# Second router of a macaron layer: unread 512-column matmuls on TensorE, and waits for constants moved to their first use

**Trace summary.** The page is one execution under the profiler, slowest core; times in us unless marked ns, Lnnn a source line. Parts: engine busy times, 40 slices in busy tenths (PEclk is TensorE's granted clock), DMA queues, the critical chain, the costliest instruction groups (busy, mean ns, idle before and its releaser), DMA issues. The chain is left out here.

```text
span 3177.4 us, 87879 instructions
## 1 busy us (share of the span) xinstructions
PE 2652.4 (83%) x26873; PEld 2238.9 (70%) x27049; DVE 1780.7 (56%) x5194; ACT 1695.5 (53%) x4264; POOL 1349.3 (42%) x1543
## 2 busy tenths in 40 slices
PE   4429999999994884888888888849866999999998
PEld 4428999999983553666666666636645999999997
DVE  7653333333332776999999999955662333333332
ACT  4324444444442656999999999942212444444443
POOL 6864444444443442222222222203663444444444
PEclk9999999999997997999999999975667999999999
DMA  8412333333332785444444444413422333333332
GB/s 272 164 42 42 49 49 49 50 47 50 48 50 66 190 197 102 95 87 87 87 93 92 92 91 90 93 64 127 162 87 31 49 49 49 50 47 50 47 50 45
DMA packets 412342, 260.47 MB, mean 82 GB/s; under 512 B 277719, under 2 KB 379736, under 8 KB 411994
## 3 DMA queue, kind: packets, MB, share of 16 engines
q0 software_dynamic: 75136, 116.98, 19.6%
q1 hardware_dynamic: 337114, 142.35, 18.4%
HBM read 168.56 MB, written 98.97 MB: 84 GB/s over the span
## 5 line engine op out<-in xcount | busy, mean ns | idle before, releaser
L1135 DVE SCALAR_TENSOR_TENSOR ffn_hT<-ffn_psH,ffn_hT 128x512 f16<-128x512 f32 x544 | 376.4, 692 | 1014.2 <-ACT ffn_hT L1097 1014.2
L1041 PE MATMUL ffn_psH<-ffn_xT,const_w 128*128 128x256 f16 x6528 | 739.9, 274 | 2.7 <-DVE ffn_xT L1128 1.6
L1055 PE MATMUL ffn_psY<-const_w,ffn_hT 128*128 x6528 | 734.9, 273 | 0.0
L1041 PEld LDWEIGHTS ffn_psH<-ffn_xT,const_w 128*128 x6528 | 640.9, 98 | 80.0 <-issue 3.6
L1055 PEld LDWEIGHTS ffn_psY<-const_w,ffn_hT 128*128 128x128 f16 x6528 | 638.7, 98 | 72.4
L1773 ACT ACTIVATE att_prob<-att_psS,att_shift 128x192 f32<-128x192 f32 (+1 forms) x2048 | 593.0, 397 | 16.6 <-DVE att_shift L1802 16.6
L1720 PE MATMUL att_psT<-const_ident,att_prob 128*128 128x128 f32 x2048 | 328.8, 283 | 148.4 <-DVE att_probT L1809 132.4
L1097 ACT ACTIVATE ffn_hT<-ffn_psH 128x512 f16<-128x512 f32 x544 | 324.7, 597 | 239.1 <-PE ffn_psH L1041 239.1
L1108 ACT ACTIVATE ffn_y<-ffn_psY,ffn_entry 128x256 f32<-128x256 f32 x272 | 114.0, 470 | 624.5 <-PE ffn_psY L1055 624.5
L1720 PEld LDWEIGHTS att_psT<-const_ident,att_prob 128*128 128x128 f32 x2048 | 214.6, 140 | 228.9 <-DVE att_probT L1809 164.8
L1809 DVE TENSOR_TENSOR att_probT<-att_psT,att_probT 128x512 f16<-128x512 f32 x512 | 352.2, 688 | 9.1 <-ACT att_probT L1763 1.1
(11 more groups left out here) (176 smaller groups left out, 3620.0 us busy)
## 6 DMA issues: line engine op xcount, KB each, us to landing
att_k<-scratch_ks SPq DMA_DIRECT2D x192, 96.0 KB
att_v<-scratch_vs POOLq DMA_DIRECT2D x128, 136.0 KB, 2.8
att_v<-scratch_vs POOLq DMA_DIRECT2D x64, 272.0 KB, 4.8
route_w<-in_L_ffn_W SPq DMA_DIRECT2D x16, 1024.0 KB, 6.5
att_q<-scratch_qs SPq DMA_DIRECT2D x768, 16.0 KB, 2.1
scratch_vs<-qkv_vrow SPq DMA_DIRECT2D x16, 544.0 KB, 4.5
route_x<-in_L_attn_hidden_states SPq DMA_DIRECT2D x16, 512.0 KB, 7.2
scratch_acc<-in_L_attn_hidden_states SPq DMA_DIRECT2D x16, 512.0 KB, 7.7
```

The source lines that it names most:

```text
L1041: ins = pe.matmul(psH[f2][:, f * SLOTS:(f + 1) * SLOTS], w1[:, wh, k * FFN + col:k * FFN + col + P], xT[b][xh][:, k, :], start=(k == 0 and ...
L1055: ins = pe.matmul(psY[b][:, h * D:(h + 1) * D], hT[b][hh][:, f, h * P:(h + 1) * P], w2[:, wh, f * D:(f + 1) * D], start=(f == 0 and (wh, h ...
L1135: dve.scalar_tensor_tensor(hT[b][1][:, 2 * f2:2 * f2 + 2, :].rearrange("p f n -> p (f n)"), psH[f2][:, :], 0.0, hT[b][0][:, 2 * f2:2 * f2 ...
```

**Starting point.**

| quantity | value |
|---|---|
| time, median of 3 | 3166.12 us (3164.28 to 3172.39) |
| the profiled execution's own time | 3178.91 us |
| span of the profile | 3177.4 us |
| busy PE, DVE, ACT, POOL, whole span | 83%, 56%, 53%, 42% |
| mean granted TensorE clock, whole span | 0.947 of full |
| router 2 in the span | about 2104 to 2400 us |
| 2104 to 2108 us, granted clock | 0.55 |
| 2200 to 2240 us, busy of 40 us: PE, DVE, ACT, POOL | 35.73, 27.03, 11.65, 25.61 |
| 2200 to 2240 us, granted clock | 0.67 |
| 2440 to 2480 us (feed-forward 2), busy PE and granted clock | 40.00 of 40, 1.00 |

**Reference program.**

```python
def ffn(x, Wr, W1, W2):                       # 8 experts, the best 2 of each token
    xf = x.reshape(t, D)
    probs = softmax(xf @ Wr, axis=-1)
    topk_probs, topk_experts = top_k(probs, 2)
    for e in range(8):                        # at most cap tokens for one expert
        gate = sum(where(topk_experts == e, topk_probs, 0.0), axis=-1)
        vals, idx = top_k(where(any(topk_experts == e), gate, -inf), cap)
        h = relu(xf[idx] @ W1[e]) @ W2[e]
        y = y.at[idx].add(where(isfinite(vals), vals, 0.0)[:, None] * h)
    return y

x = x + 0.5 * ffn(layernorm(x), Wr, W1, W2)
x = x + attention(layernorm(x))               # ends with: out @ Wout + bout
x = x + 0.5 * ffn(layernorm(x), Wr, W1, W2)
```

**Change tried.** In router 2 alone, PE issues matmuls of 512 columns (weights and columns both taken from the first expert's W1, which has been in on-chip memory since router 1) into PSUM banks that the kernel overwrites later without reading these results: 40 as the phase begins, ahead of the first transposes, and 8 ahead of the transposes of each of the 16 groups. In the turn of a group, the wait for the copies of the group before comes ahead of the 8 matmuls, and the wait for the normalised tokens behind them. In both routers the wait for Wr moves from the start of PE's work to the first score; in router 2 the waits for Wout's low half and for POOL's constants move to the first project.

```diff
+STIR_FIRST, STIR = 40, 8
...
         @block.tensor
         def _(pe):
-            pe.wait_ge(wr_in, 16)
             if first_time:
                 pe.wait_ge(const_set, CONST_LINKS)
-            else:
-                pe.wait_ge(start, 4)
-                pe.wait_ge(wout_lo, 1)
-
             def turn_attention(g):
...
             def project(g):
+                if g == 0:
+                    pe.wait_ge(start, 4)
+                    pe.wait_ge(wout_lo, 1)
                 pe.wait_ge(at_lo, g + 1)
...
+            def stir(out, times):
+
+                for _ in range(times):
+                    pe.matmul(out, c["w1"][:, 0, 0, 0:P], c["w1"][:, 0, 0, 0:GTOK], start=True, stop=True)
+
             def turn(g):
-                pe.wait_ge(xn_ready, g + 1)
                 if g > 0:
                     pe.wait_ge(kept0, g)
                     pe.wait_ge(kept1, g)
+                if not first_time:
+                    stir(psT[0][:, :], STIR)
+                pe.wait_ge(xn_ready, g + 1)
                 for j in range(GROUP):
...
             def score(g):
+                if g == 0:
+                    pe.wait_ge(wr_in, 16)
                 pe.wait_ge(kept0, g + 1)
...
             def step(g):
+                if not first_time and g == -4:
+                    stir(psA[0][:, :], STIR_FIRST)
                 if not first_time and exists(g + 4):
                     turn_attention(g + 4)
```

**Estimate beforehand.** The prediction took router 2 to be bound by a slow-clocked PE while POOL waits. About 27 us from 16 groups and some 3 us at the start made about 30 us less: 3136 us, range 3118 to 3168 us.

**Effect.** New time over old: 0.9905, so faster.

| | before | after |
|---|---|---|
| median | 3167.09 us (3164.28 to 3172.39, 4 runs) | 3137.19 us (3136.87 to 3139.48, 4 runs) |
| ratio | | 0.9905, 95% interval 0.9888 to 0.9922 |
| mean granted clock of the span | 0.947 | 0.968 |

The change makes the kernel 29.9 us faster. The profiled execution of before took 3178.91 us, 12 us more than its median, and that of after 3137.52 us; so differences between the two traces (41.5 us in all) are larger than the difference of the medians.

A forecast was written before the change was run, and what follows sets the result against it.

The forecast's parts named there:

- PE's clock binds the phase: Steady groups of router 2: PE, busy nearly all of 13.5 us a group, swings between 2.4 and 1.2 GHz; POOL waits.
- The 8 matmuls fit in the gap at full clock: PE's 2.50 us wait for the attention's low half: 8 matmuls estimated at 2.2 us, costing nothing; 3.9 us at half clock.
- POOL becomes the bound: Steady groups of router 2, if the clock holds: POOL without its 17.2 us of waiting needs 10.6 us a group.
- The ceiling: Router 2's groups: the most that could be gained, 2.9 us a group, 46 us in 16 groups.
- I take about 60% of the ceiling, 27 us: Router 2's 16 groups: 27 us of 46 us expected, since VectorE's chain and the first groups will keep some.
- The 40 at the start save some 3 us: Start of router 2: matmuls mostly fill PE's 28.63 us idle; first transposes and projection at full clock, some 3 us less.
- group term: The part of the forecast gain from router 2's 16 groups: 27 us.
- start term: The part of the forecast gain from the start of router 2: some 3 us.
- The clock falls after a gap: PE in router 2: the clock falls to 1.2 GHz soon after a 2.50 us wait for the attention's low half.
- The other side: Router 2's groups: clock stays at 1.2 GHz despite stirring, 3215 us, or 3190 us if some groups fall; slower had 0.14.

**Why the prediction was right.**

The prediction was 3136 us (3118 to 3168) with a chance of 0.76 for faster; measured were 3137.19 us, 29.9 us less than before, ratio 0.9905 (0.9888 to 0.9922).

**The main cause** is TensorE's clock in the 16 groups of router 2. Before, the granted clock of the steady groups was 0.67 of full speed: it swung between 2.4 and 1.2 GHz, and six projection matmuls took 0.83 us or 1.46 us. With 8 unread matmuls of 512 columns ahead of each group's transposes it is 0.96, a group takes 11.0 us instead of 13.5 us, and POOL, which waited 17.2 us in 81 us for entries, waits 0.6 us. With these matmuls alone, without the 40 at the start, the kernel took 3138.58 us against 3173.6 us of before on the same chip (ratio over all executions 0.9898, 0.9882 to 0.9915), the whole gain. With the moved waits alone it took 3171.12 us (0.9991, 0.9979 to 1.0004), and with the waits and the 40 at the start 3170.52 us (0.9996, 0.9983 to 1.0009). No run has the groups' matmuls with the waits in their old places; in the steady group read in the trace the order made no difference, since the normalised tokens for the transposes at 2243.32 us were finished at 2239.87 us, before the unread matmuls began at 2241.59 us.

**"PE's clock binds the phase" held.** With 24 unread matmuls in each group instead of 8 the clock was 0.98 and the time that of before (3175.24 us against 3173.78 us on the same chip, ratio 1.0004, 0.9991 to 1.0018): there PE was at work without a pause, and a group took 13.35 us. So what counts is PE's time between one projection and the next, and a slow clock is only one way to lengthen it.

**"The 8 matmuls fit in the gap at full clock" held; the price was too high.** They were estimated at 2.2 us, by twice the price of a 256-column matmul, from a row of six that is 0.83 us long; in the trace they push the next work back by 1.73 us, 0.216 us each, and 24 of them push it back by 5.18 us, again 0.216 us each. A part of the difference is that the length of a row includes the end of its last matmul: behind such a row of six the next begins after 0.76 us, and by that the estimate would have been 2.0 us. The rest was not traced. The Trainium skill ("TensorE: Matmul & The Clock Gate", "Wait — 56ns, not 53.3ns?") gives 215.7 ns from start to start for 512 columns at 2.4 GHz; the trace agrees with its 0.216 us.

**"POOL becomes the bound" held, at 11.0 us a group instead of the 10.6 us predicted.** The step that was mis-sized took all of POOL's 17.2 us of waiting in six groups off the 81 us. A send that has waited shows no issue gap (time in which the engine waits for nothing that the profile shows); when it doesn't wait it has one of 0.30 us, which makes 10.9 us a group. In the trace after, POOL's sends, gaps and pows are 57.1 + 17.2 + 7.3 + 0.2 = 81.8 us for 59 sends, 11.1 us a group, with 0.6 us of waiting left. The ceiling was 2.5 us a group and not 2.9.

**"I take about 60% of the ceiling, 27 us" came near by luck.** The discount was for VectorE's chain and for the first groups, and neither kept anything. In the steady groups VectorE's wait for the projection fell from 15.4 to 0.9 us in 81 us, and a group takes what POOL needs. In the first groups the granted clock was 1.00 from 2156 to 2192 us, where before it was 0.50 from 2160 to 2184 us, and the first send comes 7.9 us earlier. What was too large was the number of groups: 16 were counted, but the last four take 41.5 us of sending in both traces, so that the 32.7 us which the sending stage lost all lie in the first twelve. With the 7.9 us that is 40.6 us between the two traces. The medians differ by less, 29.9 us, as the profiled execution before was 12 us above its median.

**"The 40 at the start save some 3 us" failed.** The working was that the first transposes and the first projection run at full clock. The transposes do, but POOL's first pow, which hangs on the first projection, began at 2144.23 us before, at 2144.59 us after, and at 2144.47 us with the moved waits alone, where the transposes began 5.9 us earlier than before (2124.27 against 2130.14 us). The path of the start goes through the load of Wout and the copies of the attention; after the change PE idles 2.59 us behind the transposes, and the first projection falls back to 1.2 GHz (1.25 us for its first six matmuls, then 1.46 us). In single traces the 40 go with an earlier first send (2175.88 us with the whole change, 2179.66 us without the 40), but the times do not show it: 3137.19 and 3138.58 us, on two chips and with ranges that overlap. So the total of 30 us was right by a group term that was too small, from a ceiling, a share and a number of groups that were all off, and a start term that no time shows.

**"The clock falls after a gap" was only a part.** With each of the 8 cut from 512 columns to 32 they took 0.35 us, a gap of 2.25 us stayed, the clock of the steady groups was 0.65, and the kernel took 3162.29 us (0.998, 0.9967 to 0.9993): instructions in that place are not enough. But the clock also fell where PE had no gap, as the last section shows. What the narrow matmuls still gained, 0.2% by the ratio and 0.4% by the medians, lies in that trace in the first groups (clock 0.91 from 2160 to 2200 us, 0.54 before); its cause stays open.

**The other side** was a clock that stays at 1.2 GHz despite the unread matmuls, for 3190 to 3215 us; with the 8 matmuls no run showed it. The Trainium skill (the same page, "What's actually happening") says that the slow clock is the default and that activity lifts it. The trace agrees in so far as it was lifted and held in the steady groups, 0.96 against 0.67.

**What to carry to other kernels.**

If the granted clock of a pipelined stage swings and its matmuls set the pace, matmuls whose results nobody reads can be put where the engine waits anyhow. Here 1.73 us of them in a gap of 2.50 us gained 1%, a row of 0.35 us gained 0.2 to 0.4%, and 5.18 us, longer than the gap, gained nothing; sizes between these were not run. Before sizing the gain, add up what the next engine needs with its issue gaps, since that is where the gain ends, and count only the groups in which the slow engine sets the pace (here twelve of 16). Test such a change in parts: here no measured time needs the 40 matmuls at the start, and the moved waits gave nothing by themselves.

**What the runs showed of the hardware beyond that.**

The clock can fall while PE is never idle. With 24 unread matmuls a group, window and timeline of PE around one such fall:

```profile
2244.00:2248.00 4.00, 4.00 (x39) 3.93 (x37) 3.47 (x18) 0.00 (x0) 1.16 (x3) 0.76 1.01 333
```

```profile
2243.42 0.83 PE L527 MATMUL route_psP<-route_wout,route_atT 128*128 128x256 f16 x6
2244.08 0.25 PE L572 MATMUL route_psR<-route_chosen,const_before 128*128 128x32 bf16 x4
2244.19 0.22 PE L575 MATMUL route_psR<-route_chosen,const_ident 128*128 128x24 bf16 x3
2244.26 0.24 PE L578 MATMUL route_psR<-route_chosen,const_ones 128*128 128x8 bf16 x4
2244.36 2.01 PE L558 MATMUL route_psR<-route_wr,route_xnT 128*128 128x8 f32 x16
2246.22 1.95 PE L510 MATMUL route_psA<-const_ident,route_at 128*128 128x128 f32 x8
2247.97 6.10 PE L534 MATMUL route_psT<-const_w 128*128 128x512 f16 x24
```

Ahead of the fall PE ran the router's narrow matmuls, of 32 columns and fewer; the transposes behind them took 1.95 us, where they take 1.07 us at full clock. A busy PE of 4.00 in 4.00 us is thus no sign of a full granted clock. In the unread matmuls that follow the clock came back: the 24 took 6.10 us instead of 5.34. With the change as it is, such a fall took 3.41 us instead of 1.89 us for the 8 matmuls, and the next projection was at full speed:

```profile
2229.11 1.27 PE L510 MATMUL route_psA<-const_ident,route_at 128*128 128x128 f32 x8
2230.18 3.41 PE L534 MATMUL route_psT<-const_w 128*128 128x512 f16 x8
...
2234.71 0.83 PE L527 MATMUL route_psP<-route_wout,route_atT 128*128 128x256 f16 x6
```

Where the clock swings, the times also spread more: on one chip 13 executions of before, with mean clocks of 0.945 to 0.952, lay between 3164.06 and 3181.31 us, and 10 with 24 unread matmuls in each group, with clocks of 0.969 to 0.972, between 3170.33 and 3177.08 us. That the swing is the cause was not tested.
